# Adapter selection on the products of y with A in place of on A, in a fused convolution, dense and LoRA kernel

**Trace summary.** The page is one execution under the profiler, slowest core; times in us unless marked ns, Lnnn a source line. Parts: engine busy times, 40 slices in busy tenths (PEclk is TensorE's granted clock), DMA queues, the critical chain, the costliest instruction groups (busy, mean ns, idle before and its releaser), DMA issues.

```text
span 1628.5 us, 23420 instructions
## 1 busy us (share of the span) xinstructions
PE 1586.8 (97%) x8808; PEld 810.6 (50%) x8808; DVE 1200.4 (74%) x2101; ACT 373.0 (23%) x480; POOL 43.8 (3%) x86
## 2 busy tenths in 40 slices
PE   7499999999999999999999999999999999999998
PEld 5344455555555555555555555555555555555554
DVE  4689787777787777777777778777778777777761
ACT  2463222222122222122222212212212122212210
POOL 1211000000000000000000000000000000000000
PEclk9799999999999999999999999999999999999999
DMA  6831221112122112122111112111212211212211
GB/s 254 251 116 40 78 78 71 53 58 77 52 77 77 52 52 77 52 77 77 61 52 67 61 68 77 65 52 64 77 52 77 77 52 52 77 52 77 77 39 39
DMA packets 28101, 121.56 MB, mean 75 GB/s; under 512 B 3632, under 2 KB 5936, under 8 KB 22960
## 3 DMA queue, kind: packets, MB, share of 16 engines
q1 hardware_dynamic: 27504, 120.12, 20.9%
q10 hardware_dynamic: 576, 1.16, 0.2%
HBM read 87.11 MB, written 34.16 MB: 74 GB/s over the span
## 4 chain that ended last, share of the span: by engine, by line
PE 90%; DVE 4%; issue 3%; DMA 1%; ACT 1%; POOL 1%; ACTq 0%; DVEq 0%; POOLq 0%
PE out_ps L958 26%; PE out_ps L964 26%; PE out_ps L960 26%; PE conv_ps L938 9%; PE out_ps L993 2%; DVE wst L640 1%; DMA bst<-in_lb 1%; ACT wst L458 1%; DVE bsel L668 1%; PE conv_ps L927 1%; PE t_ps L951 0%; DVE amax L545 0%; DVE xsp L588 0%; PE t_ps L953 0%; DVE yy_mem L584 0%
## 5 line engine op out<-in xcount | busy, mean ns | idle before, releaser
L958 PE MATMUL out_ps<-wst,yt_mem 128*128 128x512 f16 x1984 | 590.4, 379 | 1.6 <-DVE yy_mem L656 1.6
L960 PE MATMUL out_ps<-wst,yt_mem 128*128 128x512 f16 x1984 | 590.2, 379 | 0.0
L964 PE MATMUL out_ps<-wst,yt_mem 128*128 128x512 f16 x1984 | 589.6, 378 | 0.0
L960 PEld LDWEIGHTS out_ps<-wst,yt_mem 128*128 128x128 f16 x1984 | 192.6, 97 | 236.4 <-issue 1.9
L964 PEld LDWEIGHTS out_ps<-wst,yt_mem 128*128 128x128 f16 x1984 | 158.7, 97 | 176.2 <-issue 1.1
L958 PEld LDWEIGHTS out_ps<-wst,yt_mem 128*128 128x128 f16 x1984 | 161.0, 97 | 156.5 <-issue 3.2
L604 DVE SCALAR_TENSOR_TENSOR yy_mem<-yy_mem,yb 128x256 f32<-128x256 f32 x240 | 105.4, 480 | 169.6 <-ACT yy_mem L413 169.6
L406 ACT ACTIVATE xsp<-yy_mem,scl 128x1024 f16<-128x1024 f32 x120 | 137.8, 1149 | 374.9 <-DVE yy_mem L584 374.9
L588 DVE SCALAR_TENSOR_TENSOR xsp<-yy_mem,scl,xsp 128x1024 f16<-128x1024 f32 x120 | 153.9, 1282 | 74.3 <-ACT xsp L406 74.3
L938 PE MATMUL conv_ps<-xsp,g_sp 128*128 128x256 f16 x1440 | 176.9, 272 | 5.1 <-DVE yy_mem L596 2.6
L413 ACT ACTIVATE yy_mem<-conv_ps,es 128x512 f32<-128x512 f32 x120 | 82.4, 687 | 420.5 <-PE conv_ps L938 419.1
(11 more groups left out here) (96 smaller groups left out, 813.9 us busy)
## 6 DMA issues: line engine op xcount, KB each, us to landing
xq<-in_xq SPq DMA_DIRECT2D x32, 1026.5 KB, 4.9
wst<-in_xr SPq DMA_DIRECT2D x62, 512.0 KB, 3.7
out<-wst SPq DMA_DIRECT2D x62, 512.0 KB, 2.6
wst<-in_wt SPq DMA_DIRECT2D x8, 2048.0 KB, 15.6
bst<-b_parts_scratch SPq DMA_DIRECT2D x18, 64.0 KB, 9.0
yy_mem<-in_xr SPq DMA_DIRECT2D x2, 512.0 KB, 4.5
out<-yy_mem SPq DMA_DIRECT2D x2, 512.0 KB, 2.6
xsp<-in_g SPq DMA_DIRECT2D x1, 768.0 KB, 5.2
```

The lines of the kernel that those rows point to most:

```text
L958: nc.tensor.matmul(out_ps[:, c, :], yh, w_part(c, k, 0), start=(k == 0), stop=False)
L960: nc.tensor.matmul(out_ps[:, c, :], yh, w_part(c, k, 1), start=False, stop=False)
L964: nc.tensor.matmul(out_ps[:, c, :], yl, w_part(c, k, 0), start=False, stop=False)
```

**Old kernel.**

- median of 3 runs: 1629.33 us (1629.3 to 1629.76)
- profiled execution, its own time: 1630.3 us
- its span: 1628.5 us
- TensorE matmul busy: 1586.8 us (97%), 8808 instructions
- VectorE busy: 1200.4 us (74%), 2101 instructions
- ScalarE busy: 373.0 us (23%)
- GpSimd busy: 43.8 us (3%)
- chain that ended last: PE 90%, DVE 4%, issue 3%
- L951, A products of 32 columns: 496
- L953, A products of 16 columns: 496

**Computes.**

```python
y = conv_general_dilated(x, weight, padding=[(4, 4)], feature_group_count=4) + ctx[:, :, None] + bias[None, :, None]
dense = jnp.einsum('bsd,od->bso', y, W) + b
A, Bw = lora_A[adapter_idx], lora_B[adapter_idx]          # (3, 16, 2048), (3, 2048, 16), picked per sample
lo = jnp.einsum('bsr,bor->bso', jnp.einsum('bsd,brd->bsr', y, A), Bw)
return x + dense + jnp.where(use_lora, lo, 0)
```

**Change tried.** TensorE multiplies y with all three A matrices (96 columns for the high part of y, 48 for the low part). select_a is gone; stack_t multiplies each half of the 96 products with the mask and sums over halves and adapters in one reduction. The mask is multiplied once with the scale of A. TensorE waits for ts_ready of the step before in place of asel_ready.

```diff
--- before.py
+++ after.py
@@ -61,7 +61,7 @@
 
 LORA_ROWS = [(0, 1, 1), (16, 2, 1), (32, 1, 2), (48, 2, 2), (64, 3, 1), (96, 1, 3)]
 BIAS_ROW = 112
-STEP_LINKS = 32
+STEP_LINKS = 31
 BCOLS = P * 6 + L // P
 
 TOP = 13
@@ -103,13 +103,12 @@
         bst = sb("bst", [P, ADAPTERS * L], BF16)
         bsel = sb("bsel", [P, L], BF16)
         a_sp = sb("a_sp", [P, KT, 2, AR], F16)
-        asel = sb("asel", [P, KT, 2, RANK], F16)
         g_sp = sb("g_sp", [P, 2, COMBOS, GROUPS, P], F16)
         ctxb = sb("ctxb", [P, GROUPS, N], F32)
         t_stack = sb("t_stack", [P, P], BF16)
         tt = sb("tt", [P, P], BF16)
         eye = sb("eye", [P, P], BF16)
-        t_sel = sb("t_sel", [P, ADAPTERS, RANK], F32)
+        t_sel = sb("t_sel", [P, 2, ADAPTERS, RANK], F32)
         t_f = sb("t_f", [P, RANK], F32)
         lmask = sb("lmask", [P, ADAPTERS, N], F32)
         b_mask = sb("b_mask", [P, N, ADAPTERS], F32)
@@ -205,7 +204,7 @@
         tt_done = sem("tt_done")
         tt_ready = sem("tt_ready")
         bsel_ready = sem("bsel_ready")
-        asel_ready = sem("asel_ready")
+        lmask_ready = sem("lmask_ready")
         out_done = sem("out_done")
         evac = sem("evac")
 
@@ -671,42 +670,32 @@
                     else:
                         ins.then_inc(bsel_ready, 1)
 
-            def select_a(n):
-
-                a_by = a_sp[:].rearrange("p k s (a r) -> p a (k s) r", a=ADAPTERS)
-                to = asel[:].rearrange("p k s r -> p (k s) r")
-                for a in range(ADAPTERS):
-                    m = lmask[:, a, bass.ds(n, 1)]
-                    if a == 0:
-                        link(nc.vector.tensor_scalar(to, a_by[:, a], m, None, ALU.mult))
-                        settle()
-                    elif a == 1:
-                        link(nc.vector.scalar_tensor_tensor(to, a_by[:, a], m, to, ALU.mult, ALU.add))
-                        settle()
-                    else:
-                        nc.vector.scalar_tensor_tensor(to, a_by[:, a], m, to, ALU.mult, ALU.add).then_inc(asel_ready, 1)
-
             def stack_t(n, par):
                 c = xcol(par)
                 dve.wait_ge(t_done, n + 1)
+                if isinstance(n, int) and n == 1:
+                    dve.wait_ge(lmask_ready, 1)
                 if isinstance(n, int) and n == 0:
 
                     scale = None
                     link(nc.vector.memset(oinv[:, 0, :], 1.0))
                     mask = lmask[:, :, 0:1].rearrange("p a n -> p (a n)")
-                    link(nc.vector.tensor_tensor(t_sel[:], t_ps[:, 0:AR].rearrange("p (a r) -> p a r", r=RANK),
+                    link(nc.vector.tensor_tensor(t_sel[:, 0], t_ps[:, 0:AR].rearrange("p (a r) -> p a r", r=RANK),
                                                  mask.unsqueeze(2).to_broadcast([P, ADAPTERS, RANK]), ALU.mult))
                     settle()
-                    link(nc.vector.tensor_reduce(t_f[:], t_sel[:].rearrange("p a r -> p r a"), AX.X, ALU.add))
+                    link(nc.vector.tensor_reduce(t_f[:], t_sel[:, 0].rearrange("p a r -> p r a"), AX.X, ALU.add))
                 else:
 
                     scale = scl[:, c + 1:c + 2]
                     link(nc.vector.tensor_scalar(oinv[:, par, :], inv[:, WX[0]:WX[0] + CHUNKS], inv[:, c + 1:c + 2],
                                                  None, ALU.mult))
-                    link(nc.vector.tensor_reduce(t_sel[:, 0], t_ps[:, 0:2 * RANK].rearrange("p (s r) -> p r s", r=RANK),
-                                                 AX.X, ALU.add))
+                    mask = lmask[:, :, bass.ds(n, 1)].rearrange("p a n -> p (a n)").unsqueeze(2).to_broadcast(
+                        [P, ADAPTERS, RANK])
+                    for s in range(2):
+                        link(nc.vector.tensor_tensor(t_sel[:, s], t_ps[:, s * AR:(s + 1) * AR].rearrange(
+                            "p (a r) -> p a r", r=RANK), mask, ALU.mult))
                     settle()
-                    link(nc.vector.tensor_scalar(t_f[:], t_sel[:, 0], inv[:, AX_:AX_ + 1], None, ALU.mult))
+                    link(nc.vector.tensor_reduce(t_f[:], t_sel[:].rearrange("p s a r -> p r (s a)"), AX.X, ALU.add))
                 settle()
 
                 link(nc.vector.tensor_copy(t_stack[:, 0:RANK], t_f[:]))
@@ -809,7 +798,7 @@
             w_bound(1)
             w_scale(1)
             dve.wait_ge(al_ready, 1)
-            select_a(1)
+            nc.vector.tensor_scalar(lmask[:], lmask[:], inv[:, AX_:AX_ + 1], None, ALU.mult).then_inc(lmask_ready, 1)
             for j in range(1, CHUNKS):
                 for i in range(PIECE_U):
                     if j + 1 < CHUNKS and i < MAX_U[j + 1]:
@@ -873,7 +862,6 @@
                     low_x(n + 1, nxt, 3)
                     conv_out(n + 1, nxt, 2)
                     low_y(n + 1, nxt, 2, first)
-                    select_a(n + 1)
                 if ahead and not first:
                     x_max(n + 2, par)
                 if more:
@@ -948,9 +936,9 @@
             def a_products(k, yh, yl, part):
 
                 if part == 0:
-                    return nc.tensor.matmul(t_ps[:, 0:2 * RANK], yh, asel[:, k].rearrange("p s r -> p (s r)"),
+                    return nc.tensor.matmul(t_ps[:, 0:2 * AR], yh, a_sp[:, k].rearrange("p s r -> p (s r)"),
                                             start=(k == 0), stop=False)
-                return nc.tensor.matmul(t_ps[:, 0:RANK], yl, asel[:, k, 0, :], start=False, stop=(k == KT - 1))
+                return nc.tensor.matmul(t_ps[:, 0:AR], yl, a_sp[:, k, 0, :], start=False, stop=(k == KT - 1))
 
             def dense(par, chunks, with_t, k):
                 yh, yl = yt[:, par, 0, k, :], yt[:, par, 1, k, :]
@@ -997,7 +985,8 @@
                 first = not warm and n == 1
                 more = warm or n < N - 1
                 pe.wait_ge(yl_ready, 4 * n)
-                pe.wait_ge(asel_ready, n)
+                if not isinstance(n, int) or n > 1:
+                    pe.wait_ge(ts_ready, n)
                 if first:
                     pe.wait_ge(wl_ready, UNITS // 2)
                     pe.wait_ge(wsum_ready, sums(CHUNKS))
```

**Forecast.** The prediction took TensorE to bound the warm steps, with VectorE in slack. From 1629.3 us it added 7.3 us for wider products and subtracted 1.2 us at the start: 1635.4 us, range 1632.0 to 1642.0 us.

**After the run.** Change in run time: +0.47%.

| | before | changed |
|---|---|---|
| median of 5 runs each, on one chip | 1629.76 us (1629.3 to 1631.79) | 1637.65 us (1637.3 to 1638.58) |
| ratio, 95% interval | | 1.0047 (1.0032 to 1.0061) |
| profiled execution, its own time | 1630.3 us | 1637.88 us |
| span | 1628.5 us | 1636.1 us |
| TensorE busy | 1586.8 us | 1593.5 us |

What follows compares the result with a forecast made beforehand.

Steps and rivals of the forecast that it cites:

- main term: TensorE's loop: the wider high A product adds 0.24 us a step over 16 k tiles, 7.3 us over 30 steps.
- TensorE bounds the loop: Warm steps: TensorE matmuls start back to back, about 48.3 us a step; VectorE has slack, so relieving it buys nothing.
- small products sit on a smallest spacing: A products on TensorE: 16 and 32 columns cost a floor of some 0.026 us; 48 columns stay on it.
- 96 columns at 0.040 us: High A product in each k tile: 0.040 us at 0.2157 us per 512 columns, about 0.015 us added.
- took back 1.2 us at the start: Before TensorE's first step: dropping three VectorE selections regains 1.2 of a 1.6 us wait; ScalarE's weight splits also pace it.
- the added instructions of stack_t lie in slack: VectorE, each step: two added instructions, some 0.2 us each, cost nothing.
- the first step absorbs its wider products: First step: TensorE still waits for VectorE behind its first products, so the wider products add nothing there.
- strongest way to no slowdown: Wider product hides under the following weight load, whole 1.6 us start wait goes: 1627.7 us; no chance of its own given.
- rival in which each column costs on top of a fixed addition: A products, no floor: 96 further columns add 0.040 us per k tile, 0.65 us a step, about 1647 us; no separate chance.

**Why the prediction came out where it did.**

The outcome, a kernel 7.9 us slower (1637.65 against 1629.76 us, ratio 1.0047, interval 1.0032 to 1.0061), has one main cause: the product of the high part of y with A grew from 32 to 96 columns and holds back the next matmul by 17.5 ns more, in each of the 16 k tiles of the 30 steps from the second on, in which TensorE has no idle time. The steps grew from 48.400 to 48.680 us. With both products cut back to 32 and 16 columns and everything else of the change kept, the step was 48.400 us again and the time 1629.02 us.

The forecast was 1635.4 us with a range of 1632.0 to 1642.0. Its direction and the mechanism of its main term held; two of its terms were off in size or not borne out, and one was missing. Point by point:

- It said that TensorE bounds the loop and that VectorE's relief buys nothing there. Shown: with the three old selection instructions put back beside the new ones, the step stayed at 48.680 us.
- It said that small products sit on a smallest spacing, so that widening the low one from 16 to 48 columns is free. Shown: with 16 in place of 48 columns the step did not move (48.680 us).
- It put 96 columns at 0.040 us, in proportion to 0.2157 us for 512, against a floor of 0.026 us, took the difference as 0.015 us and so came to 0.24 us a step and 7.3 us in all. The two figures differ by 0.014 us, which would have made 0.22 us a step and 6.7 us. This term was mis-sized: it measured 0.280 us a step, 8.4 us over 30 steps. (It also put the step at 48.3 us, where the trace has 48.400.) Going from 96 to 160 columns cost 0.416 ns a column; 512 of them make 0.213 us, and the 0.003 us left over are fixed per matmul. A product of 96 columns thus costs about 0.043 us, and the floor, the value of that line at 54 columns, is about 0.025 us. The proportion spread a fixed cost over the columns and so priced the product of 96 columns too low.
- It took back 1.2 us at the start, part of TensorE's first wait of 1.6 us. No trace shows that much, and the runs leave the size open. From the first weight scale to the eviction that TensorE waits for, the kernel before took 32.96 us and the changed kernel with the old selections put back 33.02 us; five executions without them took 32.28, 32.30, 32.69, 32.75 and 33.65 us. So the gain was 0.7 us in the changed kernel's profiled execution, 0.2 to 0.7 us in four of the five and nothing in the fifth. Of some 1.7 us that VectorE no longer spent there, a new wait of 0.75 us for ScalarE's weight split took a part: two engines take turns there, and unloading one soon meets the other. The times do not settle it either: with both products cut back to 32 and 16 columns the kernel took 1629.02 us beside 1629.96 us for the kernel before, an interval of 0.9983 to 1.0002.
- It held that the added instructions of stack_t lie in slack. In the loop they do: with both products narrow and the new stack_t kept, the step was the old 48.400 us. In the first step they don't, since TensorE waits for VectorE at its convolutions there: from the first to the last of these waits the traces have 23.98 us before and 24.19 us after, and stack_t, from its first instruction to the next one behind it, takes 1.65 us (from 148.02 us) and 1.85 us (from 146.99 us). All five experiments, which keep the new stack_t, have 24.18 to 24.20 us there. That is 0.2 us that the sum lacked.
- It said that the first step absorbs its wider products. It does: from TensorE's first matmul of that step to the convolution that it waits for, both traces have 24.18 us (120.04 to 144.22 and 119.00 to 143.18), and with 160 columns in place of 96 it is 24.18 us again.
- Its strongest way to no slowdown was that the wider product is hidden as the narrow one is and that the whole first wait goes. Neither came: the step grew by 0.280 us, and the wait was 1.62 us before and 1.15 us after.

TensorE's waits in that stretch, timeline of the kernel before and then of the changed one (in brackets the idle time and its releaser):

```profile
120.04 0.59 PE L958 MATMUL out_ps<-wst,yt_mem 128*128 128x512 f16 x2 [1.62 <-DVE yy_mem L656]
...
144.22 1.59 PE L938 MATMUL conv_ps<-xsp,g_sp 128*128 128x256 f16 x12 [2.51 <-DVE xsp L588]
...
168.20 1.65 PE L938 MATMUL conv_ps<-xsp,g_sp 128*128 128x256 f16 x12 [2.58 <-DVE yy_mem L596]
```

```profile
119.00 0.59 PE L946 MATMUL out_ps<-wst,yt_mem 128*128 128x512 f16 x2 [1.15 <-DVE yy_mem L655]
...
143.18 1.48 PE L926 MATMUL conv_ps<-xsp,g_sp 128*128 128x256 f16 x12 [2.22 <-DVE xsp L587]
...
151.40 1.47 PE L926 MATMUL conv_ps<-xsp,g_sp 128*128 128x256 f16 x12 [0.26 <-DVE yy_mem L595]
...
159.39 1.47 PE L926 MATMUL conv_ps<-xsp,g_sp 128*128 128x256 f16 x12 [1.34 <-DVE yy_mem L595]
...
167.37 1.54 PE L926 MATMUL conv_ps<-xsp,g_sp 128*128 128x256 f16 x12 [2.57 <-DVE yy_mem L595]
```

The waits of 0.26 and 1.34 us between the two, which the trace before lacks, add nothing: there TensorE ran its matmuls more slowly instead. The kernel with both products narrow lacks these two waits as well, and it too has 24.19 us between the outer ones. The windows view of the kernel before and then of the changed one, 8 us from just ahead of each first of the outer waits on (stretch and its length; busy us and count of PE, PEld, DVE, ACT, POOL; granted clock; DMA share; GB/s), has a granted clock of 0.79 and 1.00, and VectorE, which sets the pace there, busy for 7.12 us in both:

```profile
144.00:152.00 8.00, 7.79 (x35) 3.78 (x36) 7.12 (x22) 1.72 (x2) 0.00 (x0) 0.79 0.00 0
```

```profile
143.00:151.00 8.00, 7.82 (x42) 4.03 (x42) 7.12 (x22) 1.72 (x2) 0.00 (x0) 1.00 0.00 0
```

With the start's 0.7 us of the profiled execution the terms make 8.4 - 0.7 + 0.2 = 7.9 us, the difference of the medians. The interval of that difference is 5.2 to 9.9 us, so the first term is shown by the step times and not by this sum, and that the sum comes out to the tenth is chance: with 0.2 us at the start it would be 8.4 us. The forecast's terms, 7.3 - 1.2, made 6.1 us. In the two profiled executions the difference of spans is 7.6 us; there the scale of the first chunk also came 0.36 us earlier in the changed kernel, for no reason that the change gives.

The rival in which each column costs on top of a fixed addition (1647 us, 0.65 us a step) was wrong because it charged all 96 added columns of a k tile, where only the 42 from 54 to 96 of the high product cost anything. The range ended at 1642.0 us, so it held none of this rival, and not part of it as the prediction said.

The Trainium skill, TensorE: Matmul & The Clock Gate, section "Back-to-back issue gap", gives the spacing of an isolated matmul at the full clock as N / 2.4 + 2.5 ns, with a floor of about 25 ns for 1 to 64 columns. By these figures, as an estimate, 96 columns cost 42.5 ns, 17.5 ns above the floor, which is 0.28 us a step. The traces agree at 16, 32 and 48 columns (about 25 ns), at 96 (about 43 ns), from 96 to 160 (0.416 ns a column) and at 512 (215.7 ns); at 64 they go by the formula, which there gives 29 ns, and not by the floor: 4.2 ns more in a k tile than with 32 and 16 columns. For a stream of weight loads and matmuls the same section gives about 131 ns for 512 columns. This kernel is such a stream, with 8808 weight loads for 8808 matmuls, and its matmuls of 512 columns start 215.7 ns apart: here the measurement decides, and it is the isolated figure, 215.8 ns, that fits.

**What to carry to other kernels.**

Where TensorE has no idle time, price a small matmul by how far it holds back the next start, not by its length in the profile and not in proportion to a wide one: take the slope from two widths, the fixed part from what is left, and see which side of the smallest spacing the new width falls on. Here 48 columns were as cheap as 16, 64 cost 4 ns more than that, and 96 cost 17.5 ns more, so one could widen up to about 54 columns for nothing (54 is where the line through the measured widths meets the smallest spacing; 48 is the widest that was measured free); past that, moving work from an engine with slack onto the full one is a loss whatever the first engine saves. Then price the start on its own: an engine with slack in the loop can be the one that is waited for there.

**What else the runs showed of the hardware.**

After a wait of 2.6 us of TensorE for VectorE at a convolution of the first step, the granted clock fell in some executions and not in others: over this stretch it was 0.74 to 0.76 in four of the seven traces and 1.00 in three. The windows view of the changed kernel from 166 us on (columns as in the windows above: stretch, busy times, granted clock, DMA):

```profile
166.00:172.50 6.50, 5.13 (x22) 2.61 (x23) 3.69 (x7) 1.59 (x4) 1.16 (x1) 0.74 0.00 0
```

and of the kernel with only the low product narrow, over the same stretch:

```profile
166.00:172.50 6.50, 5.28 (x31) 3.06 (x32) 3.69 (x7) 1.76 (x4) 1.16 (x1) 1.00 0.00 0
```

The mean granted clock was 0.74 in the first and 1.00 in the second. In the first, eight matmuls of 512 columns went at about 0.43 us each, the lower level of 1.2 GHz, in place of 0.216. That took about 1.6 us there; in the second, TensorE reached the next half of the step earlier and waited 1.0 us for an eviction, so that only half a microsecond was left of it (from that convolution to the transpose of step 2, 45.13 us in the first and 44.62 us in the second). Differences of this size between two profiled executions are not the change's, which is why the terms above are taken over 28 steps or between two events of one engine.
